# Routing a mixture of experts by a slot-to-token map, with row-adding stores in place of a gather and a weighted sum

### Which function is being tuned?

```python
# L0 ffn: 4096 tokens, 8 experts, top 2, hidden 384
w, idx = top_k(xf @ Wr, 2); w = softmax(w)
comb = sum_k w[:, k] * one_hot(idx[:, k])
y = einsum(silu(xf @ W1[e]) * (xf @ W3[e]), W2[e])        # for each expert
x = x + gb * einsum('nec,ne->nc', y, comb)                # gb: one row of 256 for each of the 4 batches
# L1 attention: 8 heads of 128
h = layernorm(x) * (1 + ca) + sa
x = x + ga * attention(h)
```

### What was edited?

Routing stores the normalised rows in token order, with four numbers of metadata beside each (token, two weights, first expert). It turns the slots into a map from slot to token: for each of the 64 tile-choice pairs two one-hot matrices (lane of the slot; block of the slot, times the token's number) are multiplied on TensorE and summed in PSUM. The first experts gather their rows by that map, scale each result by weight and gate on VectorE, and add it to memory by an indirect DMA: even tiles into a copy of x that the Mamba block stored, odd tiles into a second table filled with zeros. The attention block loads both tables with plain DMAs and adds them.

```diff
             def fill(c, g):
-                rows, n, tiles = (d["slots0"], g, 3) if g < FILL0 // 3 else (d["slots1"], g - FILL0 // 3, 2)
-                first_row = c * ((FILL0 if g < FILL0 // 3 else FILL1) * P) + n * tiles * P
-                part = rows[first_row:first_row + tiles * P, :].rearrange("(a p) e -> p a e", p=P)
-                sp.dma_start(part, zeros_over(tiles, rows.shape[1])).then_inc(S["filled"], 16)
+                first_row = c * (FILL1 * P) + g * 2 * P
+                part = d["slots1"][first_row:first_row + 2 * P, :].rearrange("(a p) e -> p a e", p=P)
+                sp.dma_start(part, zeros_over(2, ROW)).then_inc(S["filled"], 16)
+
+            def fill_more(c, g):
+                first_row = (c * CT + g * 2) * P
+                part = d["more0"][first_row:first_row + 2 * P, :].rearrange("(a p) e -> p a e", p=P)
+                sp.dma_start(part, zeros_over(2, E)).then_inc(S["filled"], 16)
+
+            def store_x(c):
+                sp.wait_ge(S["out_added"], (c + 1) * 2)
+                rows = d["sums0"][c * CH:(c + 1) * CH, :].rearrange("(j p) e -> p j e", p=P)
+                sp.dma_start(rows, sh.x[:, c * CT:(c + 1) * CT]).then_inc(sh.x_stored, 16)
...
-                    sp.dma_start(h_rows[:, bass.ds(b * TPB + th * CT, CT), :], row8[:, th * CT:(th + 1) * CT, :]).then_inc(rows_copied[th], 16)
+                    rows = d["rows0"][bass.ds(b * T + th * CH, CH), 0:E].rearrange("(j p) e -> p j e", p=P)
+                    sp.dma_start(rows, row8[:, th * CT:(th + 1) * CT, :]).then_inc(rows_copied[th], 16)
...
+            sp.wait_ge(meta_ready, 1)
+            with nc.allow_non_contiguous_dma(reason="four numbers a row"):
+                sp.dma_start(d["rows0"][:, E:].rearrange("(t p) c -> p t c", p=P), meta[:]).then_inc(meta_stored, 16)
+            for th in range(CPB):
+                sp.wait_ge(rows_copied[th], 16 * B + 1)
+            sp.wait_ge(meta_stored, 16)
...
-            pool.wait_ge(slots_ready, 1)
-            for th in range(CPB):
-                pool.wait_ge(rows_copied[th], 16 * B + 1)
-
-            for i in range(TILES):
-                for k in range(2):
-                    nc.gpsimd.indirect_dma_start(out=d["slots0"], out_offset=bass.IndirectOffsetOnAxis(ap=sh.slot_of[:, k, i:i + 1], axis=0),
-                                                 in_=h_rows[:, i, :], in_offset=None).then_inc(scattered, 16)
-            pool.wait_ge(scattered, 2 * TILES * 16)
+            for dst, pattern, base, step in ((token, [[P, TILES]], 1, 1), (spare, [[0, 1]], B * T + 1, 1), (lane, [[1, P]], 0, 0),
+                                             (block_at, [[1, TILES0]], 0, 0)):
+                nc.gpsimd.iota(dst[:], pattern=pattern, base=base, channel_multiplier=step,
+                               allow_small_or_imprecise_dtypes=True).then_inc(consts_ready, 1)
+
+            of_token = lambda b: token[:, b * TPB:(b + 1) * TPB].rearrange("p (k t o) -> p k t o", k=1, o=1).broadcast_to([P, 2, TPB, TILES0])
+            for b in range(B):
+                pool.wait_ge(block_hot, b + 1)
+                nc.gpsimd.tensor_tensor(hot_block[:, b % 2], hot_block[:, b % 2], of_token(b), ALU.mult).then_inc(block_set, 1)
...
+            for b in range(B):
+                pe.wait_ge(lane_hot, b + 1)
+                pe.wait_ge(block_set, b + 1)
+                for k in range(2):
+                    for j in range(TPB):
+                        last = nc.tensor.matmul(held_ps[:], hot_lane[:, b % 2, k, j, :], hot_block[:, b % 2, k, j, :],
+                                                start=(b == 0 and k == 0 and j == 0), stop=(b == B - 1 and k == 1 and j == TPB - 1))
+                last.then_inc(held_done, 1)
 
...
+            link(nc.vector.tensor_copy(meta[:, :, 0], token[:]))
+            dve.wait_ge(exp_ready, 1)
+            link(nc.vector.tensor_scalar(wsum[:], sh.weight[:, 1], 1.0, None, ALU.add))
+            link(nc.vector.reciprocal(sh.weight[:, 0], wsum[:]))
+            link(nc.vector.tensor_tensor(meta[:, :, 2], sh.weight[:, 1], sh.weight[:, 0], ALU.mult))
+            nc.vector.tensor_tensor(meta[:, :, 1], sh.weight[:, 0], meta[:, :, 2], ALU.subtract).then_inc(meta_ready, 1)
 
             dve.wait_ge(ranked, 2)
             link(nc.vector.tensor_copy(total[:], tot_ps[:].rearrange("p t e -> p e t")))
@@ -1087,12 +1130,25 @@
             for k in range(2):
                 link(nc.vector.tensor_tensor(scores[:], mask[:, k], cand[:], ALU.mult))
                 link(nc.vector.tensor_reduce(slot[:, k], scores[:], AX_X, ALU.add))
-            nc.vector.tensor_copy(sh.slot_of[:], slot[:]).then_inc(slots_ready, 1)
-            dve.wait_ge(exp_ready, 1)
-            link(nc.vector.tensor_scalar(wsum[:], sh.weight[:, 1], 1.0, None, ALU.add))
-            link(nc.vector.reciprocal(sh.weight[:, 0], wsum[:]))
-            link(nc.vector.tensor_tensor(sh.weight[:, 1], sh.weight[:, 1], sh.weight[:, 0], ALU.mult))
-
+            link(nc.vector.tensor_copy(slot_i[:], slot[:]))
+            link(nc.vector.tensor_scalar(slot_i[:], slot_i[:], 7, None, ALU.arith_shift_right))
+            link(nc.vector.tensor_copy(block_of[:], slot_i[:]))
+            link(nc.vector.scalar_tensor_tensor(out=lane_of[:], in0=block_of[:], scalar=float(-P), in1=slot[:], op0=ALU.mult, op1=ALU.add))
+            wide = lambda a, b, n: a[:, :, b * TPB:(b + 1) * TPB].rearrange("p k (t o) -> p k t o", o=1).broadcast_to([P, 2, TPB, n])
+            every = lambda a, n: a[:].rearrange("p (k t o) -> p k t o", k=1, t=1).broadcast_to([P, 2, TPB, n])
+            for b in range(B):
+                if b >= 2:
+                    dve.wait_ge(held_done, b - 1)
+                nc.vector.tensor_tensor(hot_block[:, b % 2], wide(block_of, b, TILES0), every(block_at, TILES0), ALU.is_equal).then_inc(block_hot, 1)
+                nc.vector.tensor_tensor(hot_lane[:, b % 2], wide(lane_of, b, P), every(lane, P), ALU.is_equal).then_inc(lane_hot, 1)
+            dve.wait_ge(held_done, B)
+            link(nc.vector.tensor_scalar(sh.gather_i[:], held_ps[:], -1.0, 0.0, ALU.add, ALU.max))
+            link(nc.vector.tensor_copy(held[:], held_ps[:]))
+            link(nc.vector.tensor_scalar(empty[:], held[:], 0.0, None, ALU.is_equal))
+            link(nc.vector.scalar_tensor_tensor(out=empty[:], in0=empty[:], scalar=spare[:, 0:1], in1=held[:], op0=ALU.mult, op1=ALU.add))
+            link(nc.vector.tensor_scalar(sh.add_i[:], empty[:], -1.0, None, ALU.add))
+            for b in range(1, B):
+                link(nc.vector.tensor_scalar(sh.later[:, b - 1], held[:], float(b * T), None, ALU.is_gt))
...
+        @block.gpsimd
+        def _(pool):
+            def gather(j):
+                if j >= U:
+                    pool.wait_ge(x_turned, j - U + 1)
+                    pool.wait_ge(weight_chain, 2 * (j - U + 1))
+                nc.gpsimd.indirect_dma_start(out=xs[:, j % U, :], out_offset=None, in_=d["rows0"],
+                                             in_offset=bass.IndirectOffsetOnAxis(ap=sh.gather_i[:, j:j + 1], axis=0)).then_inc(x_in[j % U], 16)
+
+            def add(j):
+                pool.wait_ge(y_copied, j + 1)
+                if j >= 2:
+                    pool.wait_ge(added[j % 2], j // 2 * 16)
+                nc.gpsimd.indirect_dma_start(out=d[("sums0", "more0")[j % 2]], out_offset=bass.IndirectOffsetOnAxis(ap=sh.add_i[:, j:j + 1], axis=0),
+                                             in_=ys[:, j % U, :], in_offset=None, compute_op=ALU.add).then_inc(added[j % 2], 16)
+
+            AHEAD, BEHIND = 3, 3
+            for j in range(AHEAD):
+                gather(j)
+            pool.wait_ge(sh.x_stored, 16 * B * CPB)
+            for j in range(TILES0 + BEHIND):
+                if j + AHEAD < TILES0:
+                    gather(j + AHEAD)
+                if j >= BEHIND:
+                    add(j - BEHIND)
+            for i in range(2):
+                pool.wait_ge(added[i], TILES0 // 2 * 16)
...
+            def read_weight(j, r, q):
+                dve.wait_ge(x_in[r], q * 16 + 16)
+                if not early(j, U):
+                    dve.wait_ge(y_copied, j - U + 1)
+                at = weight[:, r:r + 1]
+                nc.vector.scalar_tensor_tensor(out=at, in0=xs[:, r, E + 3:E + 4], scalar=sh.owner[:, bass.ds(j, 1)], in1=xs[:, r, E + 1:E + 2],
+                                               op0=ALU.is_equal, op1=ALU.mult).then_inc(weight_chain, 1)
+                dve.wait_ge(weight_chain, j * 2 + 1)
+                nc.vector.tensor_tensor(at, at, xs[:, r, E + 2:E + 3], ALU.add).then_inc(weight_chain, 1)
+
+            def gate_rows(j, r):
+                for b in range(1, B):
+                    before = sh.mods[:, 2, 0, :] if b == 1 else gate_row[:, r, :]
+                    if b > 1:
+                        dve.wait_ge(gate_chain, j * (B - 1) + b - 1)
```

(114 more changed lines are left out.)

50 lines of the change are left out of this document (19 added, 31 removed).

### What does the profiler show before the change?

How to read it: one execution, slowest core, us unless ns; L and a number is a source line. 1 busy time by engine, 2 the same in 40 slices (tenths; PEclk the granted TensorE clock), 3 DMA queues, 4 the chain that set the end, 5 groups by cost and what they waited for, 6 DMA issues and landing times. The chain is left out here.

```text
span 3117.0 us, 37717 instructions
## 1 busy us (share of the span) xinstructions
PE 2633.4 (84%) x11376; PEld 1725.6 (55%) x11377; DVE 2089.7 (67%) x4427; ACT 1157.2 (37%) x2271; POOL 1148.6 (37%) x494
## 2 busy tenths in 40 slices
PE   6788888888877508999399999999999999929998
PEld 3233333343333505777267767766777777727776
DVE  4999999999998501222377758784777577535554
ACT  4556566656643202222133413341344143201111
POOL 1798898898896160000210001020102000224444
PEclk8899999999998558999699999999999999959999
DMA  4455555654553522111300000010000000024553
GB/s 152 170 165 166 181 171 153 188 174 150 188 182 108 208 95 88 59 60 57 114 21 8 1 18 18 1 35 22 15 1 28 14 1 1 28 97 110 130 129 69
DMA packets 148491, 278.70 MB, mean 89 GB/s; under 512 B 16060, under 2 KB 101868, under 8 KB 147692
## 3 DMA queue, kind: packets, MB, share of 16 engines
q1 hardware_dynamic: 127052, 238.85, 24.0%
q0 software_dynamic: 20736, 35.80, 5.1%
q10 hardware_dynamic: 544, 2.10, 0.2%
HBM read 210.03 MB, written 62.47 MB: 87 GB/s over the span
## 5 line engine op out<-in xcount | busy, mean ns | idle before, releaser
L678 POOL TENSOR_TENSOR dbx<-u,b_all 128x2048 f32<-128x2048 f32 x128 | 578.3, 4532 | 105.5 <-DVE u L752 51.6
L418 PE MATMUL y_ps<-hc,ident 128*128 128x512 f32 x768 | 403.7, 642 | 119.8 <-DVE hc L832 118.9
L571 ACT ACTIVATE da_ps<-delta,a_neg 128x512 f32<-128x512 f32 x512 | 346.2, 688 | 322.8 <-DVE hc L832 316.9
L1577 POOL DMA_INDIRECT at_y<-outs,slot_of x64 | 63.0, 984 | 820.3 <-DVE x L1862 457.9
L1822 ACT COPY at_pt<-at_pt_ps 128x512 f32<-128x512 f32 (+3 forms) x384 | 171.3, 481 | 505.5 <-PE at_pt_ps L1712 504.1
L418 PEld LDWEIGHTS y_ps<-hc,ident 128*128 128x128 f32 x768 | 139.4, 198 | 346.8 <-DVE hc L832 250.9
L1608 POOL DMA_INDIRECT slots<-at_r_rows,slot_of x64 | 64.3, 1004 | 672.9 <-DVE slot_of L1960 654.6
L1724 PE MATMUL at_o_ps<-at_pt,at_v 128*128 128x128 f32 x2304 | 299.9, 276 | 2.9 <-DVE at_attn L2034 2.9
L1701 PE MATMUL at_s_ps<-at_qk 128*128 128x512 f32 (+3 forms) x768 | 292.4, 491 | 5.0 <-DVE at_v L2010 3.1
L1724 PEld LDWEIGHTS at_o_ps<-at_pt,at_v 128*128 128x128 f32 x2304 | 277.5, 192 | 11.6 <-issue 11.3
L1812 ACT ACTIVATE at_probs<-at_s_ps,at_small 128x128 f32<-128x128 f32 (+7 forms) x256 | 191.5, 748 | 232.6 <-DVE at_small L2021 232.4
(11 more groups left out here) (291 smaller groups left out, 4659.3 us busy)
## 6 DMA issues: line engine op xcount, KB each, us to landing
b_all<-bc_rows SPq DMA_DIRECT2D x128, 512.0 KB, 4.6
c_all<-bc_rows SPq DMA_DIRECT2D x128, 512.0 KB, 5.2
e_w<-L_ffn_w SPq DMA_DIRECT2D x32, 512.0 KB, 5.3
slots<-zeros SPq DMA_DIRECT2D x40, 260.0 KB, 6.1
e_xs<-slots SPq DMA_DIRECT2D x16, 650.0 KB, 7.2
slots<-zeros SPq DMA_DIRECT2D x24, 384.0 KB, 6.3
w<-L_ffn_W SPq DMA_DIRECT2D x24, 384.0 KB, 8.9
e_xs<-slots SPq DMA_DIRECT2D x72, 128.0 KB, 2.0
```

The costliest lines, as they stand in the source:

```text
L418: mm = nc.tensor.matmul(y_ps[par][:], sh.ident[:], hc[:, at % RING_H, :], start=False, stop=last)
L571: nc.scalar.activation(da_ps[s % RING_DA][:], delta[:, c % 2, m, :], ACT.Exp, scale=sh.a_neg[:, m, n:n + 1]).then_inc(S["da_ready"], 1)
L678: nc.gpsimd.tensor_tensor(dbx[:, at % RING_DBX], pair, rows, ALU.mult).then_inc(S["dbx_ready"], 1)
```

### How fast was the old version?

| | |
|---|---|
| time, median of 3 (lowest to highest) | 3121.29 us (3119.28 to 3121.49) |
| profiled execution, time and span | 3119.1 us, 3117.0 us |
| PE (TensorE matmul) busy | 2633.4 us, 84% |
| DVE (VectorE) busy | 2089.7 us, 67% |
| ACT (ScalarE) busy | 1157.2 us, 37% |
| POOL (GpSimd) busy | 1148.6 us, 37% |
| mean granted TensorE clock | 0.929 |
| GpSimd product of 128x2048, mean | 4532 ns |
| VectorE operation on 128x256 in routing | 0.42 us |
| TensorE weight load ahead of the warm stretch (128x128, at 1181 to 1185 us) | 0.34 us |
| GpSimd add DMA of one tile, second experts: busy, and start to start in a run of them | 1.56 us, 1.87 us |
| weights of the first experts, 24 loads of 384 KB | DMA at 362 to 376 GB/s from 1055 to 1078 us |

### What was predicted before the run?

The prediction took GpSimd to bound the kernel twice, by scatters in routing and gathers at the attention's start, while TensorE is idle. 3121 - 56 + 3 - 21 - 1 = 3046 us, 8 times in 10 between 3024 and 3085 us.

### Faster or slower?

New time over old: 0.9726, so faster.

The changed kernel took 3032.91 us (median of 4 executions, 3031.74 to 3038.89), against 3120.28 us for the kernel before on the same chips: a ratio of 0.9726, with a 95% interval of 0.9709 to 0.9743. That is 87.4 us less. Its profiled execution has a span of 3030.0 us at a mean granted clock of 0.938.

What follows compares the result with a forecast made beforehand.

Steps and rivals of the forecast that it cites:

- two smaller terms: Change from first experts to attention: 3 us charged for the last adds, 21 us saved by starting from four plain loads.
- the largest term: Routing: with the scatters (82 us) replaced by a slot-to-token map, the first experts start some 56 us earlier.
- The slowest member of the map: Routing: 64 small matmuls on a slow clock, some 0.4 us each; TensorE's 26 us bound the map.
- Its own terms: Routing: 82 us of scatters removed; casts, reciprocal, tables, product, matmuls, index arithmetic added; gathers about 6 us against a 10 us load.
- One term inside: Routing: a GpSimd product of 1152 elements takes 2.6 us, scaled from 4.53 us for 2048.
- The experts' pace: First experts: a tile stays TensorE-bound at 4.43 us; VectorE's about 3.8 us and GpSimd's 1.3 + 1.9 us fit under it.
- The strongest way to a slower kernel: First experts: waiting adds or VectorE's waits stretch a tile to 5.7 us, 91 us in all, about 3137 us; slower: 0.05.
- The metadata store: Routing: a 16-byte-per-row store behind the expert weights could cost 10 to 20 us of the gain.
- The failed step: Attention's later batches: TensorE-bound, so fewer VectorE operations give only about 0 to 2 us.

### Why was the prediction right, and where its parts missed?

Forecast were 3046 us and a saving of 75 us; measured were 3032.9 us and 87.4 us. The direction and the main cause held. One step failed, two smaller terms were off the other way, and the largest term was right in part by luck.

**The main cause is the routing stage.** Before, GpSimd issued 64 scatters one behind the other, 1.27 us apart, while TensorE idled for 109 us. The map replaces them by 36 us (1077.1 to 1113.3 us) of casts, one-hot tables, small matmuls and index arithmetic. With the map alone (results stored by slot, fetched and combined as before) the kernel took 3060.3 us instead of 3120.8, and routing 107.7 us instead of 164.7. The forecast for this step was 56 us, the traces show 55.1 us in the changed kernel and 57.0 us with the map alone. The slowest member of the map was named and sized well: 64 small matmuls, forecast 26 us, measured 27.55 us at a granted clock of 0.50. The sum around it was less good than its result. Its own terms (82 us of scatters, 4 us for gathers that land sooner than the load, against 33.6 us of casts, reciprocal, tables, matmuls and index arithmetic) give 52 us and not 56. The map took 36.2 us, about 3 us more. What made up for it had no term: behind the last scatter 8.1 us passed to the next block's first load of rows, behind the index arithmetic only 1.9 us pass to the first gather.

**One term inside was too small and cost 1.5 us.** GpSimd's product of 1152 elements was scaled from a product of 2048 to 2.6 us; it took 4.09 us beside VectorE's one-hot table of 2048 (2.28 us), and VectorE's next table took 3.27 instead of 1.36 us beside it. The first product stands ahead of the first matmul, so its 1.5 us delay the map; the other three are hidden behind TensorE. With the map alone a cast that takes 0.20 us elsewhere took 2.10 us and ended with a product of GpSimd (at 1105.10 and 1105.05 us). The Trainium skill, page "SBUF — State Buffer", section "SBUF: two separate sides", says that these two engines share a port pair, and that whichever holds it (a VectorE operation with two SBUF inputs against a GpSimd one that reads SBUF is such a case) keeps it for the whole instruction while the other blocks. The trace agrees for VectorE, whose operations end with or just behind GpSimd's; how much of GpSimd's 4.09 us is such a wait no run separates.

**The experts' pace did not change, as forecast.** VectorE's work for a tile grew by gate rows, weight and scaling, and GpSimd got a gather and an add; from first product to last result the block took 326.7 against 326.1 us. The strongest way to a slower kernel was that adds which wait for each other stretch a tile from 4.43 to 5.7 us. It didn't happen, because an add lands 3.8 us after its issue and only has to wait for the one two tiles before. With all adds in one table, each waiting for the last, they start 4.6 us apart on average and the kernel took 3051.0 us: even then 18 us, not 91. The metadata store that could have cost 10 to 20 us stayed hidden behind the map: it was issued at 1071.5 us and landed 13.3 us later, long before the index arithmetic at 1111.3 us. With the map alone, which has no such store, routing was 1.9 us shorter (107.7 against 109.6 us), and 1.8 us of that is index arithmetic that it leaves out as well.

**The failed step: "the later batches are TensorE-bound; fewer VectorE operations give 0 to 2 us".** The attention became 18.4 us shorter from its first transposition to the next block. With three chained VectorE operations put back for each of 24 tiles it took 16.6 us more again, and with the gathers put back instead its batches took the same 294.2 us. So VectorE's operations were the main cause. The three stretches that held these operations became 19.6 us shorter (the attention's end 1.2 us longer), and the operations put back 15.7 of them; where the other 3.9 us come from is open. The reason is in the first 135 us of a batch, where VectorE does the next batch's combination: TensorE is busy 9 tenths or more of the stage on average, but there it waits at times for an output of VectorE, such as that of a projection, and VectorE works in the order of its program, with a tile of the combination ahead of it. At the costliest place TensorE waited 3.10 us with five such operations and 1.05 us with two. The granted clock fell to 0.74 of full speed in the 5 us around the long wait and stayed at 1.00 around the short one, and the product behind the wait took 3.68 instead of 1.99 us. This one place makes 3.7 us of a batch. The share of busy time hid this. The two middle batches became 7.4 and 8.2 us shorter, and the stretch to the first batch's output 4.0 us; the last batch, which never had a combination to do, kept its 285.6 us. Of the 7.4 us, 4.0 us are idle time of TensorE (15.5 before, 11.5 after), and 3.4 us are shorter busy time for the same matmuls (286.2 and 282.8 us), of which the one product above makes 1.7 us.

**Two terms of the change of blocks were too kind.** I charged 3 us for the last adds and took off 21 us for the attention's start, 18 us together; the stretch gave 11.4 us. Behind the last result 9.6 us pass to the next block instead of 3.2, so 6.4 us and not 3: the last add is issued 0.3 us behind its result and, like the others, should land about 3.8 us later; what takes the other 5.5 us is open. Adds are not alone in this: from the end of GpSimd's last indirect DMA in a block to its first instruction in the next 7.8 us pass here and 8.0 us behind the attention's scatters. Such a change of blocks had its price in the kernel before, in the 8.1 us behind routing's scatters. The start itself became 18.4 us shorter, 19.9 instead of 38.3 us. The sums and statistics took 6.4 us (forecast about 7), but TensorE waited for the attention's output weights, queued behind the new loads of both tables: it started 4.6 us behind the first row. With that wait moved to the weights' first use the stretch was 4.0 us shorter, though the total (3031.9 us) did not move by more than executions differ.

The sum of the misses: 17.4 us more from the attention than forecast, 6.6 us less from the change of blocks, 1 us less from routing, 0.3 us less from the second experts, and 2.4 us more from the Mamba block, which varied between 1013.0 and 1018.6 us in kernels that run it alike or nearly so.

### What carries over to other kernels?

Where a chain of DMA issues on one engine bounds a stage, an index map built with one-hot matmuls on the idle TensorE can replace it; price it by its slowest engine, here TensorE at the slow clock. Before calling a stage bound by TensorE and the other engines' work in it free, look at the waits inside each repetition: an in-order VectorE that does side work between two outputs which TensorE needs costs its wait and, as here, can cost clock behind it. Where a block ends with indirect DMAs on GpSimd, give the change of blocks a price of its own. When a new load goes into a queue, look which old wait sits behind it.

### What did the runs show of the hardware that I had not expected?

- Around a TensorE wait of 3.10 us in a busy stage the granted clock was 0.74 over 5 us, and around one of 2.76 us 0.66, with weight loads of 0.34 and 0.33 instead of 0.19 us; a wait of 1.05 us at the same place left it at 1.00, and so did one of 2.67 us at another place.
- An indirect DMA that adds 128 rows of 1 KB into memory landed 3.8 us after its issue (median), and such adds in series started 4.6 us apart on average. GpSimd was busy 1.55 to 1.6 us of that. The Trainium skill, page "Perfetto Trace Analysis", section "DMA Instruction — SWDGE (GPSIMD)", says that the end shown for such an instruction is that of descriptor generation, not of the data's movement; the trace agrees in so far as the landing comes some 2.2 us behind the end shown.
- GpSimd's product on 1152 elements took 4.09 us beside VectorE's work, where 4.53 us for 2048 had let me expect 2.6 us, and a cast of VectorE beside such a product took 2.10 instead of 0.20 us.
- Behind a block whose last work is GpSimd's indirect DMAs the next block's first load or instruction started 6.9 to 8.1 us after the last of them had ended on GpSimd (12.3 us in one run, with no cause found); behind VectorE's arithmetic it was 1.9 us, behind plain stores 3.2 us after the last result.
